# Two linear-attention and expert layers on one core: a reordered first attention, output products moved behind the experts, single-block tiles spread, and half of the normed rows written by GpSimd

**Trace summary.** How to read it: one execution, slowest core, us unless ns; L and a number is a source line. 1 busy time by engine, 2 the same in 40 slices (tenths; PEclk the granted TensorE clock), 3 DMA queues, 4 the chain that set the end, 5 groups by cost and what they waited for, 6 DMA issues and landing times.

```text
span 995.1 us, 20613 instructions
## 1 busy us (share of the span) xinstructions
PE 850.0 (85%) x5482; PEld 770.1 (77%) x5482; DVE 677.8 (68%) x1859; ACT 486.8 (49%) x1117; POOL 513.1 (52%) x503
## 2 busy tenths in 40 slices
PE   5998995999995497879999999998999999999700
PEld 4778884899984496768888888887899999999700
DVE  7677784655553978898999999995444444444456
ACT  6477642767764572124444444434344443434356
POOL 2336462455552001477888888771455454545435
PEclk9899997999998556889999999998999999999965
DMA  6931015677775201011111111044677777777678
GB/s 176 387 129 42 25 57 147 190 202 215 211 205 165 109 1 42 22 46 43 50 44 54 43 56 45 30 125 126 193 209 208 212 206 207 210 210 195 193 229 285
DMA packets 152225, 137.97 MB, mean 139 GB/s; under 512 B 14254, under 2 KB 124812, under 8 KB 150892
## 3 DMA queue, kind: packets, MB, share of 16 engines
q1 hardware_dynamic: 139436, 111.05, 38.7%
q0 software_dynamic: 12736, 26.31, 7.7%
HBM read 90.92 MB, written 42.19 MB: 134 GB/s over the span
## 4 chain that ended last, share of the span: by engine, by line
PE 52%; DVE 19%; issue 10%; DMA 7%; ACT 6%; POOL 3%; SPq 2%; DVEq 1%; POOLq 1%; ACTq 0%; PEldq 0%
PE PS L697 15%; PE PS L709 15%; PE PS L759 5%; PE PS L780 4%; DVE ARENA L1765 3%; DMA ybuf<-ARENA,DST 3%; DMA ARENA<-ybuf 2%; PE PS L598 2%; POOL disp L499 2%; DVE XN L1806 2%; PE PS L781 2%; ACT XN_ROWS L864 2%; PE PS L687 2%; DVE B L1781 2%; PE PS L537 1%
## 5 line engine op out<-in xcount | busy, mean ns | idle before, releaser
L445 POOL DMA_INDIRECT ybuf<-ARENA,DST x206 | 197.8, 960 | 238.8 <-DVE ARENA L1681 126.7
L1001 ACT ACTIVATE ARENA<-PS,ARENA 128x256 f32<-128x256 f32 (+1 forms) x448 | 167.6, 456 | 167.5 <-PE PS L697 135.0
L697 PE MATMUL PS<-ARENA,XN 128*128 128x256 f32 (+1 forms) x896 | 204.3, 372 | 12.8 <-issue 7.4
L709 PEld LDWEIGHTS PS<-XN,ARENA 128*128 128x128 f32 x1648 | 200.8, 193 | 5.7 <-ACT ARENA L1001 1.1
L709 PE MATMUL PS<-XN,ARENA 128*128 128x128 f32 x1648 | 203.2, 276 | 0.7 <-ACT ARENA L1001 0.7
L697 PEld LDWEIGHTS PS<-ARENA,XN 128*128 128x128 f32 x896 | 156.2, 194 | 34.6 <-issue 13.4
L780 PE MATMUL PS<-XN,TOEP 128*128 128x256 f32 x512 | 153.6, 382 | 1.5 <-POOL XN L2027 1.5
L2036 POOL DMA_INDIRECT disp<-XN_ROWS,POS x128 | 128.5, 1004 | 38.4 <-issue 38.4
L2027 POOL TENSOR_TENSOR XN<-ARENA 128x1024 f32<-128x1024 f32 x48 | 92.2, 1949 | 94.7 <-ACT ARENA L1075 94.1
L781 PEld LDWEIGHTS PS<-XN,TOEP 128*128 128x128 f32 x512 | 97.6, 191 | 13.0
L499 POOL DMA_INDIRECT disp<-XN_ROWS,POS x64 | 63.6, 993 | 82.3 <-DVE POS L1264 60.7
(11 more groups left out here) (277 smaller groups left out, 1382.6 us busy)
## 6 DMA issues: line engine op xcount, KB each, us to landing
XN<-in_L_ffn_w SPq DMA_DIRECT2D x144, 256.0 KB
XN<-in_L_ffn_W SPq DMA_DIRECT2D x80, 256.0 KB
ARENA<-disp SPq DMA_DIRECT2D x94, 130.0 KB, 2.3
disp<-XN SPq DMA_DIRECT2D x10, 1040.0 KB, 15.9
ARENA<-ybuf SPq DMA_DIRECT2D x32, 256.0 KB, 4.5
X<-in_L_attn_x SPq DMA_DIRECT2D x16, 256.0 KB, 4.5
ARENA<-ybuf SPq DMA_DIRECT2D x8, 512.0 KB, 5.3
ARENA<-XN_ROWS SPq DMA_DIRECT2D x16, 256.0 KB, 2.6
```

The lines of the kernel that those rows point to most:

```text
L445: pool.indirect_dma_start(out=ybuf, out_offset=bass.IndirectOffsetOnAxis(ap=DST[:, q, h:h + 1], axis=0), in_=F_Y[q % 2][:, h, :], in_offse ...
L697: last = pe.matmul(PS[:, 2 + 2 * par + c // 2, (c % 2) * SLOT:(c % 2) * SLOT + n], F_W1[q][:, c * P:(c + 1) * P], F_X[par][:, 0:n], start= ...
L709: last = pe.matmul(PS[:, 6 + par, h * D:(h + 1) * D], F_H[par][:, c, h * P:(h + 1) * P], F_W2[q][:, c, :], start=(c == 0), stop=(c == FC - 1))
L1001: last = nc.scalar.activation(F_H[par][:, c, 0:n], PS[:, 2 + 2 * par + c // 2, (c % 2) * SLOT:(c % 2) * SLOT + n], func, bias=F_PAR[par][: ...
```

**Starting point.**

| what | value |
|---|---|
| median of three runs | 996.84 us |
| the profiled execution, its own time | 997.4 us |
| its span in the trace | 995.1 us |
| busy TensorE / VectorE / ScalarE / GpSimd | 850.0 / 677.8 / 486.8 / 513.1 us |
| mean granted TensorE clock | 0.916 of full speed |
| attention, 25 to 150 us: TensorE / VectorE / ScalarE busy | 116.9 / 93.3 / 77.8 us |
| first rows of the layer 0 experts fetched, start in the chain | 167.7 us, 3.33 us long |
| expert tiles in the steady part: first and second product in the chain | 1.73 us and 1.78 us |
| merge, first gate to last norm in the chain | 321.7 to 365.8 us |
| layer 1 experts, stretch 720 to 800 us: TensorE busy | 79.84 of 80 us |

**Computes.**

```python
# layer 0, attention: 16 heads of 8, per sequence of 256 tokens
Q, K, V = x @ Wq, x @ Wk, x @ Wv
Qf, Kf = elu(Q) + 1.0, elu(K) + 1.0
num = einsum('bhlm,bhmn->bhln', Qf, einsum('bhlm,bhln->bhmn', Kf, V))
out = num / (einsum('bhlm,bhm->bhl', Qf, Kf.sum(2)) + EPS)
s = out @ Wo
# layer 0, experts: 8 experts, one for each token; D = 128, F = 512
e = argmax(x @ centroids.T)
xn = layernorm(x) * ln_g[e] + ln_b[e]
y = x + relu(xn @ W1[e] + b1[e]) @ W2[e] + b2[e]
# between the layers the kernel forms silu(y) * s + x and its layer norm
# layer 1: a recurrence over time (TOEP products), then 8 experts, two for each token
logits = x @ gate_w + gate_b                       # the two best experts
y = gelu(x @ w1[e] + b1[e]) @ w2[e] + b2[e]        # weighted sum of the two
```

**Modification.** Four things change.

1. Attention: key and query halves are released separately; the queries have two PSUM banks, ScalarE forms relu(K) beside exp(K), so that VectorE needs one operation for the keys instead of two. VectorE's division writes its result to S. The products with Wo leave the loop. Two pairs of them run behind the attention loop, the other six behind the last tile of the layer 0 experts. VectorE copies their results from PSUM to S.
2. Experts: singles stand at tile 7 and at every 4th (layer 0) or 8th (layer 1) tile behind it, instead of at the end. The loop body covers 8 tiles. Results have four buffers instead of two, with a semaphore each, and the first four tiles' weights and rows are asked for ahead of the barrier.
3. Merge: GpSimd writes the normed rows of 4 of the 8 tiles of each pair, ScalarE those of the other 4.
4. The tables of the single tiles are made in fewer tiles of the prologue (1 to 3 instead of 1 to 4).

```diff
-def blocks(la, t):
-    return 1 if isinstance(t, int) and t >= WHOLE[la] else HALVES
+FIRST_SINGLE, PERIOD = 7, (4, 8)
+ROUND = 8
+OUT_EARLY = 2
+def single(la, t):
+    n = t - FIRST_SINGLE
+    return n // PERIOD[la] if n >= 0 and n % PERIOD[la] == 0 else None
...
-        F_Y = [t4(HALVES, D) for _ in range(2)]
+        F_Y = [t4(HALVES, D) for _ in range(WB)]
...
+        def pe_out(pe, first, end):
+            def turn_out(i):
+                pe.wait_ge(AT.out_made, 2 * i + 2)
+                pe.wait_ge(AT.ot_kept, i)
+                for j in range(PT):
+                    last = pe.transpose(PS[:, 2 + j // GT, j % GT * P:(j % GT + 1) * P], S[:, i * PT + j, :], IDENT[:])
+                last.then_inc(AT.o_turned, 1)
+            def out_weights(i):
+                pe.wait_ge(AT.ot_kept, i + 1)
+                if i >= 2:
+                    pe.wait_ge(s_ahead, i - 1)
+                for j in range(PT):
+                    last = pe.matmul(M_S[i % 2][:, j, :], M_OT[i % 2][:, j, :], WA[:, 3, :], start=True, stop=True)
+                last.then_inc(AT.s_made, 1)
+            turn_out(first)
+            for i in range(first, end):
+                if i + 1 < end:
+                    turn_out(i + 1)
+                if i == 0:
+                    pe.wait_ge(AT.out_made, G)
+                out_weights(i)
...
             def body(g):                       # TensorE, attention
                 par = g % 2
-                if g + 1 < G:
-                    project(g + 1)
                 if g == 0:
                     pe.wait_ge(N0.lg_kept, LEAD)
                 sums(g, par)
-                if g > 0:
-                    turn_back(g - 1)
                 if g + LEAD < G:
                     turn(g + LEAD)
                 if g == G - 3:
                     totals()
+                if g + 1 < G:
+                    project(g + 1)
                 apply(g, par)
-                if g > 0:
-                    final(g - 1)
                 if g + LEAD < G:
                     logits(g + LEAD)
...
             def apply(i):                      # ScalarE, merge
                 act.wait_ge(s.rs_made, i + 1)
-                for j in range(PT):
+                for j in range(GT):
                     last = nc.scalar.activation(XN[:, i * PT + j, :], X[:, i * PT + j, :], ACT.Identity, ...
...
+        def ahead(v, i):                       # VectorE
+            v.wait_ge(AT.s_made, i + 1)
+            v.tensor_copy(pair(S, i), M_S[i % 2]).then_inc(s_ahead, 1)
...
             def gate(i):
                 v.wait_ge(got[i % YB], 16 * (i // YB + 1))
+                v.wait_ge(s_ahead, i + 1)
                 v.tensor_tensor(M_Y[i], M_Y[i], pair(S, i), ALU.mult).then_inc(b.post_steps, 1)
...
+            for i in range(OUT_EARLY, PAIRS - 2):
+                ahead(v, i)
             for i in range(PAIRS + 1):
+                if i in (1, 2):
+                    ahead(v, PAIRS - 3 + i)
                 if i < PAIRS:
                     gate(i)
...
+        def pool_merge(pool):
+            s = LNS
+            for i in range(PAIRS):
+                pool.wait_ge(s.rs_made, i + 1)
+                for j in range(GT, PT):
+                    last = pool.tensor_scalar(XN[:, i * PT + j, :], X[:, i * PT + j, :], M_SM[i % 4][:, 7, j:j + 1],
+                                              M_SM[i % 4][:, 8, j:j + 1], ALU.mult, ALU.add)
+                last.then_inc(s.xp_made, 1)
...
             arrive(sp)
+            for t in range(WB):
+                first_weights(sp, 0, t)
             for s in (D0.sent0, D0.sent1):
                 sp.wait_ge(s, 16 * GT * G // 2)
-            load_rows(sp, 0, 0, 0)
-            first_weights(sp, 0, 0)
-            load_rows(sp, 0, 1, 1)
+            for t in range(WB):
+                load_rows(sp, 0, t, t)
             sp.wait_ge(phase_done, ENGINES)
...
             pe_experts(pe, 0)
+            pe.wait_ge(E0.summed, CREDIT + TILES[0])
+            pe_out(pe, OUT_EARLY, PAIRS)
             pe_norm(pe)
```

More of the change, by code:

```diff
@@ L57 @@
 WA_PARAMS = 16 * 4
-LOADS_BEFORE = ((0,) * WB, tuple((TILES[0] + WB - 1 - q) // WB for q in range(WB)))
+LOADS_BEFORE = ((0,) * 2 * WB, tuple((TILES[0] + WB - 1 - q) // WB for q in range(WB)) * 2)
 CREDIT = 2
@@ L95, in all, with blocks @@
         return self.base + self.n
-def blocks(la, t):
-    return 1 if isinstance(t, int) and t >= WHOLE[la] else HALVES
+def single(la, t):
+    n = t - FIRST_SINGLE
+    return n // PERIOD[la] if n >= 0 and n % PERIOD[la] == 0 else None
+def blocks(la, t, q):
+    if isinstance(t, int):
+        return HALVES if single(la, t) is None else 1
+    return 1 if q % PERIOD[la] == PERIOD[la] - 1 else HALVES
 def stored(la, t):
-    return 16 * sum(blocks(la, u) for u in range(t % 2, t + 1, 2))
+    before = stored(0, TILES[0] - WB + t % WB) if la else 0
+    return before + 16 * sum(blocks(la, u, u % ROUND) for u in range(t % WB, t + 1, WB))
 def stored_at(la, t, q, use, back):
@@ L111, in stored_at, with near, of_singles, of_whole @@
         return stored(la, t - back)
-    return 16 * HALVES * (2 * use + q // 2 - back // 2 + 1)
+    like, n = q + 2 * ROUND, ROUND
+    each = (stored(la, like + n - back) - stored(la, like - back)) * WB // n
+    return use * each + stored(la, like - back) - like // WB * each
+def near(la, t, q, use, by):
+    return t + by, (q + by) % ROUND, use + (q % WB + by) // WB
+def of_singles(table, la):
+    n = PERIOD[la]
+    first = FIRST_SINGLE + 1 - n
+    return table[:, first:first + n * SINGLES].rearrange("p (a b) -> p a b", b=n)[:, :, n - 1]
+def of_whole(table, numbers, la):
+    n = PERIOD[la]
+    first = FIRST_SINGLE + 1 - n
+    pieces = [(table[:, 0:first], numbers[:, 0:first])] if first else []
+    return pieces + [(table[:, first:first + n * SINGLES].rearrange("p (a b) -> p a b", b=n)[:, :, 0:n - 1],
+                      numbers[:, first:first + (n - 1) * SINGLES].rearrange("p (a b) -> p a b", b=n - 1))]
 def program(nc, a, out):
@@ L258, in tile_rounds @@
         def tile_rounds(eng, la, first, end, body):
-            start, stop = first, WHOLE[la] - 2
-            while start < WB + 1 or (stop - start) % WB:
-                body(start, start % WB, start // WB)
+            n, start, stop = ROUND, first, TILES[la] - 2
+            while start < ROUND or (stop - start) % n:
+                body(start, start % n, start // WB)
                 start += 1
-            rounds(eng, start, stop - start, body, WB)
+            with eng.Fori(0, (stop - start) // n) as it:
+                for u in range(start, start + n):
+                    body(it * n + u, u % n, it * (n // WB) + u // WB)
             for t in range(stop, end):
-                body(t, t % WB, t // WB)
+                body(t, t % n, t // WB)
         def hold(eng, s, value):
@@ L341, in program @@
         t8 = carve(KV[0])
-        F_W1 = [t8(F) for _ in range(WB)]
-        F_W2 = [t8(FC, D) for _ in range(WB)]
-        F_D = [t4(HALVES, ROW) for _ in range(WB)]
+        F_W1 = [t8(F) for _ in range(WB)] * 2
+        F_W2 = [t8(FC, D) for _ in range(WB)] * 2
+        F_D = [t4(HALVES, ROW) for _ in range(WB)] * 2
         F_C = [t4(HALVES) for _ in range(2)]
@@ L358, in program @@
         M_SM = [t7(9, PT) for _ in range(4)]
+        t9 = carve(XN2[:].rearrange("p a d -> p (a d)"), 2 * FILL * ROW + 2 * P + NT * E)
+        M_OT = [t9(PT, P) for _ in range(2)]
+        M_S = [PS[:, 4 + 2 * par:6 + 2 * par, :].rearrange("p b (j d) -> p (b j) d", d=D) for par in range(2)]
         t5 = carve()
@@ L421, in load @@
             def load(t, q, use):
-                if isinstance(t, int) and t == WHOLE[la]:
+                if blocks(la, t, q) == 1:
                     hold(sp, singles_made, la + 1)
@@ L443, in store @@
                 hold(pool, f.y_kept, t + CREDIT + 1)
-                for h in range(blocks(la, t)):
+                for h in range(blocks(la, t, q)):
                     pool.indirect_dma_start(
                         out=ybuf, out_offset=bass.IndirectOffsetOnAxis(ap=DST[:, q, h:h + 1], axis=0),
-                        in_=F_Y[q % 2][:, h, :], in_offset=None).then_inc((f.y_out0, f.y_out1)[q % 2], 16)
+                        in_=F_Y[q % WB][:, h, :], in_offset=None).then_inc(y_out[q % WB], 16)
             tile_rounds(pool, la, 0, TILES[la], store)
@@ L452, in all_stored @@
             f = FF[la]
-            for t in (TILES[la] - 2, TILES[la] - 1):
-                sp.wait_ge((f.y_out0, f.y_out1)[t % 2], stored(la, t))
+            for t in range(TILES[la] - WB, TILES[la]):
+                sp.wait_ge(y_out[t % WB], stored(la, t))
         def sp_fetch_y(sp):
@@ L713, in body @@
             def body(t, q, use):
-                turn(t + 1, (q + 1) % WB, use + (q + 1) // WB)
+                turn(*near(la, t, q, use, 1))
                 hidden(t, q, use)
-                result(t - 1, (q - 1) % WB, use + (q - 1) // WB)
+                result(*near(la, t, q, use, -1))
             if la:
```

(38 more changed lines are left out.)

207 lines of the change are left out of this document (100 added, 107 removed).

**Forecast.** The prediction took TensorE to be the limit in the attention, with VectorE next. Attention -14, early row fetch -3, singles -16, result buffers -2 and merge +9 gave -26 us: 971 us, range 956 to 986 us.

**After the run.** New time over old: 0.9842, so faster.

The kernel after takes 980.66 us (median of 4 runs, 978.99 to 985.08) beside 997.55 us of the kernel before (median of 4). The ratio is 0.9842 with a 95% interval of 0.9801 to 0.9883: about 16 us faster.

What follows compares the result with a forecast made beforehand.

Steps and rivals of the forecast that it cites:

- the attention: Attention and start of the experts: 14 us off in the loop, about 3 us off by fetching the first rows earlier.
- the spread singles: Both expert stages: nine singles per layer placed between whole tiles save 8 us in each layer, 16 us in all.
- the result buffers: Expert stages: four buffers gain little with TensorE already full in the steady part, 2 us off at the starts.
- The merge: Behind the layer 0 experts: first gate 11 us later, some gain in the loop and last norm, net 9 us added.
- the first term: Attention loop: TensorE is the limit and loses 26.1 us of busy time; VectorE limits next; 14 us off.
- The second step: Start of the layer 0 experts: fetching the first rows ahead of the barrier takes about 3 us off the chain.
- The step that failed: Expert stages: a single between whole tiles costs only TensorE's own time, 1.9 us, against 2.8 us at the end.
- The relief of ScalarE: Merge loop: relieving ScalarE gains only some 3 us over the eight pairs, since VectorE is busy 23.36 of 25 us.
- the two copies of the output products: Merge loop: two more copies of 1.2 us eat most of the some 3 us gained by relieving ScalarE.
- the rival: Attention gains 3 us only, six pairs cost 30 us, GpSimd's writes slow VectorE's loop 10 us: about 1003 us; slower: 0.03.

**Why the prediction was right, and which of its terms were not.**

The forecast was 971 us (956 to 986), faster by 26 us; the measured time is 980.66 us, faster by 16 us (ratio 0.9842, 0.9801 to 0.9883). Direction and range held. The terms held less well: the attention and the spread singles were sized far too large, the result buffers far too small. That the sum stayed in the range is in part luck, since these errors partly cancelled.

**The main cause.** Two things carry the gain, each shown by taking it away alone. The first is TensorE's 26 us of turns and products with Wo that left the attention loop. With idle work of the same size put back, the kernel took 989.85 us, the loop's last product came at 153.5 us (153.1 us before, 144.0 us after), and the first expert sum stood at 176.3 us, as in the kernel before (176.0 us), instead of 166.6 us. The second is the buffering of the expert results. With two result buffers instead of four the kernel took 991.95 us, 1.0% more than the kernel after by the ratios to the kernel before (0.9943 to 0.9842). The merge takes 6.5 us back.

**The attention: forecast 17 us off, 14 us for the loop and 3 us for an earlier fetch of rows; measured 9.4 us.** The mechanism of the first term was right, TensorE was the limit, but its size was wrong: the loop ended 9.1 us sooner. TensorE then waited 14 us for VectorE between 25 and 150 us, and with its old work put back only 5.4 us. The second step, that fetching the first rows ahead of the barrier takes about 3 us more off the chain, failed outright. It was read from a transfer at 167.7 us that is the third tile's; the kernel before asked for its first rows at 160.7 us, ahead of the barrier's end at 165.3 us. From the loop's last product to the first expert product it took 14.9 us before and 15.4 us after. In the kernel after SyncE asks for the weights of four tiles first, from 146.4 to 152.5 us, and the rows are asked for at 153.3 us, though the last send to be waited for was issued at 143.6 us. With the rows asked for first, at 146.1 us, the first product came at 155.0 us instead of 159.4 us. Then the two early pairs of output products became the next wait, and the total time (978.56 us, ratio 0.9846) did not move by more than its uncertainty.

**The singles, tiles of one block of 128 rows instead of two: forecast 8 us off in each layer by spreading them; measured 2.8 and 1.6 us.** This term was off by the most. With the singles alone put back at the end, the kernel took 983.41 us; layer 0 took 137.1 us instead of 134.3 us from first to last sum, layer 1 253.7 us instead of 252.1 us. The step that failed is that a single between whole tiles costs only TensorE's own time, about half a whole tile, 1.9 us. A round of seven whole tiles and a single in layer 1 takes 28.6 us; seven whole tiles at 3.73 us are 26.1 us, so a single costs 2.5 us there. With four buffers it costs 2.5 us at the end of layer 1 as well. The pieces in the chain around the single are VectorE's: it takes in the next tile and adds the last result in one order, and half a tile of matmuls is too short to hide that. This is read off the chain; no run tried it alone. The forecast's 2.8 us for a single at the end was about right, but its interval began with a product and ended with the last sum but one. From the last whole tile's sum to the last single's the kernel before takes 24.5 us (289.8 to 314.3 us) and 23.9 us (923.1 to 947.0 us), 2.7 us each. SyncE's queue is not the main reason: with a third of its layer 0 loads left out the time stayed (980.94 us) and the trace of that stage lost some 2 us.

**The buffers: forecast 2 us off, "since TensorE is already full in the steady part"; measured about 10 us (5 to 15 us), 8.8 us of it found in the traces.** For the middle of the stage the reason was right. Between 750 and 900 us of layer 1 TensorE ran 1044 matmuls with two buffers and 1043 with four, although VectorE waited for stores there. What was left out is everything around the middle. In layer 1 two buffers cost 4.4 us: near the start, at a late single and at the last tile VectorE's sum waited 1.6, 1.3 and 1.9 us for a store. Layer 0 lost 1.7 us, and the first gate of the merge came 2.7 us later, since TensorE ran the first output products at half clock. "Perfetto Trace Analysis" of the Trainium skill, section Optimization Strategy, says that "Consistent bubbles", one gap repeating on the engine that should be saturated, can mean too few buffers for the next tile. This case shows another picture: the missing buffers cost three single delays in layer 1 and showed no repeating gap on TensorE.

**The rest of the layer 1 gain is open.** The stage went from 259.9 us to 252.1 us. Two buffers give 4.4 us of these 7.8 us back and the singles at the end 1.6 us. The other 1.8 us no run tried alone. A part of them seems to lie in the middle of the stage, where the kernel before ran 1034 matmuls between 750 and 900 us and the kernel with four buffers and the singles at the end 1049, at nearly the same busy time (149.6 and 150.0 us). VectorE waited 21.2 us in 30 waits for stores in the kernel before, ahead of the table of destinations with its four places; with eight places this wait is gone, with two buffers too. The table, the loop of 8 tiles and the earlier tables of the singles are the candidates.

**The merge: forecast 9 us added; measured 6.5 us (7.2 us ahead of the first gate, 0.7 us less behind it).** The mechanism was right and the size a little too large: a pair of output products takes 2.66 us in the chain and not 4 us, 0.87 us for the turn and 1.79 us for the product, and the copies of one pair run beside the matmuls of another. With all eight pairs behind the attention the gate follows the last sum by 9.1 us instead of 14.6 us, but the experts start 17.5 us later and the recurrence 8.1 us later. So in the trace the place behind the experts pays; the times, 985.84 us with a ratio of 0.9878 (0.9828 to 0.9928), do not settle it. The relief of ScalarE was sized right: with ScalarE writing all rows, the merge took 60.6 us instead of 57.6 us and the kernel 984.97 us. So were the two copies of the output products in its loop: with all eight pairs early, and so without them, it took 55.3 us.

**GpSimd's writes did not slow VectorE, as the rival feared, and they hardly met it.** GpSimd writes its four tiles of a pair in 1.75 us (341.24 to 342.99 us, for one). VectorE's large multiplication and addition run at other times. They take 1.216 and 1.225 us, and 1.216 and 1.192 us with ScalarE writing all rows. Beside the writes stand VectorE's statistics of the next rows, 279 ns each with them and 278 ns without, and at their end a small addition of 128x8 (L1211), 222 ns with them and 172 ns without. "SBUF — State Buffer" of the Trainium skill, section Who interferes with whom, says that a VectorE instruction with two inputs from SBUF contends with a GpSimd instruction that reads SBUF. The small addition reads two such inputs and agrees, with 0.05 us more; no run here tries the rule on a large one.

**What stays open.** The profiled execution after is 11.8 us shorter than the one before, the medians differ by 16.9 us; the stages above are those of single executions, and the first expert product alone comes at 157.6 to 160.8 us in runs in which nothing ahead of it was changed. The last stage (50.5 us here, 47.7 to 50.7 us in the other runs) is not told apart from that.

**What to carry to other kernels.**

A busy share near 100% in the middle of a stage says nothing of its start, its end and the stage behind it: look for the waits there, where buffers are priced. Even in the middle compare the number of instructions in equal stretches, since the same share can hold 1.5% more of them. A half-size tile saves half the work only on the engine whose work it halves. When work leaves the engine that is the limit, look at how long it then waits for the next one, and at what stands first in the queues at the point where the time should be won. Work moved into a wait costs only what sticks out of it, here 7 us of the four pairs, 10.6 us, that the first gate waits for.

**What the runs showed of the hardware.**

TensorE's clock turned a small delay into a larger one in the next stage. With two result buffers TensorE stood idle for 2.11 us before the first output products, where the kernel after has 0.39 us. It was busy 1.96 us in the 4 us from 304 us on, the granted clock fell to 0.62 and then 0.52, and TensorE ran 19 matmuls in 4 us instead of 39; the gate came 2.7 us later for it. In the merge the clock stood at 0.50 (1.2 GHz) in the kernels before and after, although TensorE was busy 19 of 25 us from 325 to 350 us in the latter, and 6.00 of 6 us from 368 to 374 us in the former.
